# A graph attention kernel whose edge stage has TensorE's program written out, with the matmul groups in another order

### Which function is being tuned?

```python
ft = einsum('nhd,ed->nhe', h, W_fc)
a1, a2 = einsum('nhd,hd->nh', ft, attn_l), einsum('nhd,hd->nh', ft, attn_r)
e = leaky_relu(a1[src] + a2[dst], negative_slope=0.2)
ee = exp(e - segment_max(e, dst)[dst])
alpha = ee / segment_sum(ee, dst)[dst]
agg = segment_sum(alpha[:, :, None] * ft[src], dst)
res = einsum('nhd,ed->nhe', h, W_res)
out = layernorm(x + relu(res + agg), eps=1e-5)
```

### What was edited?

TensorE walks over all pairs with `walk_through`, which has no loop; the other engines keep `walk`. On TensorE the projection of the node rows and that of the sums stand together in `project`, and the score's destination part moves to stand with its source part, a step later. Groups of TensorE, ScalarE and VectorE change places to match.

```diff
--- before.py
+++ after.py
@@ -469,6 +469,10 @@
                 at_step[p] = start
             pair_of = {at: p for p, at in at_step.items()}
 
+            def walk_through(step):
+                for pos in range(-AHEAD, max(pair_of) + BEHIND + 1):
+                    step(lambda k=0: Pair(0, pair_of[pos + k]) if pos + k in pair_of else None)
+
             def walk(eng, step):
 
                 def at(pos):
@@ -604,7 +608,7 @@
                                                            passed_sums[b.level - 1][:, c, e0:e1], ident[:])
                             last.then_inc(sums_turned, 1)
 
-                    def project_node(b):
+                    def project(b):
                         hold(pe, res_set, b.n)
                         for c in range(C):
                             for i, j in QUARTERS:
@@ -612,8 +616,6 @@
                                 last = nc.tensor.matmul(proj[to, i, c, :], xdT[at, b.s, c * P + D * j:c * P + D * j + D],
                                                         w_res[at, at], start=(c == 0), stop=False)
                         last.then_inc(node_projected, 1)
-
-                    def project_sums(b):
                         hold(pe, aggT_set, b.n + 1)
                         for c in range(C):
                             for i, j in QUARTERS:
@@ -632,17 +634,14 @@
                                                             start=(m == 1 and k == 0), stop=(m == 0 and k == C // 2 - 1))
                         return last
 
-                    def score_dst(b):
+                    def score_pair(b):
                         wait(pe, score_set, b.p)
-                        pe.wait_ge(xdT_set, b.blks[-1].n + 1)
-                        score_part(b, 1, xdT, lambda e: e.s)
-
-                    def score_src(b):
                         if not b.level:
+                            pe.wait_ge(xdT_set, b.blks[-1].n + 1)
+                            score_part(b, 1, xdT, lambda e: e.s)
                             pe.wait_ge(xsT_set, b.blks[-1].n + 1)
                             last = score_part(b, 0, xsT, lambda e: e.i)
                         else:
-                            wait(pe, score_set, b.p)
                             for e in b.blks:
                                 pe.wait_ge(terms_in[e.s], 16 * ((e.n - LEVELS[0]) // R + 1))
                             for q in range(2):
@@ -677,33 +676,28 @@
                         a, b = (now.blks + [None])[:2] if now else (None, None)
                         la, lb = (later.blks + [None])[:2] if later else (None, None)
                         if a:
-                            project_node(a)
                             sum_by_node(a)
                         if soon:
-                            score_src(soon)
+                            score_pair(soon)
                         if la:
                             turn_dst(la)
                         if a:
-                            project_sums(a)
+                            project(a)
                         if la:
                             turn_src(la)
+                        if soon:
+                            turn_weights(soon)
                         if b:
                             sum_by_node(b)
                         if soon:
-                            turn_weights(soon)
-                        if b:
-                            project_node(b)
+                            denominators(soon)
                         if lb:
                             turn_dst(lb)
-                        if soon:
-                            denominators(soon)
                         if b:
-                            project_sums(b)
-                        if later and not later.level:
-                            score_dst(later)
+                            project(b)
                         if lb:
                             turn_src(lb)
-                    walk(pe, step)
+                    walk_through(step)
 
                 @block.scalar
                 def _(act):
@@ -739,10 +733,10 @@
                         now, soon, later, before = pair(), pair(1), pair(2), pair(-1)
                         if soon and soon.w > 1:
                             take_src(soon.blks[1])
+                        if now:
+                            take_sums(now.blks[0])
                         if before and before.w > 1:
                             square(before.blks[1])
-                        if now:
-                            take_sums(now.blks[0])
                         if later:
                             take_dst(later.blks[0])
                         if soon:
@@ -753,10 +747,10 @@
                             take_src(later.blks[0])
                         if now and now.w > 1:
                             take_sums(now.blks[1])
+                        if now:
+                            square(now.blks[0])
                         if later and later.w > 1:
                             take_dst(later.blks[1])
-                        if now:
-                            square(now.blks[0])
                         if before and before.w > 1:
                             act.wait_ge(shift_set, before.p + 1)
                             e = before.blks[1]
@@ -882,27 +876,24 @@
 
                     def step(pair):
                         now, soon, before = pair(), pair(1), pair(-1)
-                        if now:
-                            weigh(now.blks[0])
-                        if soon:
-                            match(soon)
                         if now and now.w > 1:
                             weigh(now.blks[1])
                         if soon:
+                            match(soon)
                             soft_top(soon)
                         if before:
                             finish(before)
                         if now:
                             add_up(now.blks[0])
-                        if before:
-                            normalise(before)
                         if soon:
                             take_weights(soon)
                         if before:
+                            normalise(before)
                             nc.vector.tensor_copy(out_idx[:, before.slots], all_cols[:, before.pick(), 2]
                                                   ).then_inc(out_idx_set, 1)
                         if soon:
                             share(soon)
+                            weigh(soon.blks[0])
                         if b := pair(4):
                             nc.vector.tensor_copy(idx[:, b.slots, :], all_cols[:, b.pick(), :]).then_inc(idx_set, 1)
                         if now and now.w > 1:
```

### Where does the old version spend its time?

One profiled execution on the slowest core, in us unless ns is written; L12 is line 12 of the kernel. 1 busy time (PEld: TensorE's weight loads), 2 busy tenths in 40 slices (PEclk: granted clock), 3 DMA queues, 4 the chain that ended last, 5 costly groups with the idle time before them and its releaser, 6 DMA issues. The chain is left out here.

```text
span 2223.7 us, 96880 instructions
## 1 busy us (share of the span) xinstructions
PE 2031.2 (91%) x36512; PEld 1884.5 (85%) x36512; DVE 1439.0 (65%) x4233; ACT 1486.3 (67%) x2383; POOL 1074.0 (48%) x1500
## 2 busy tenths in 40 slices
PE   7999999999999959989989989988989989889995
PEld 7999999999999958878878877877878878778884
DVE  5777777777777746656656555555656656656663
ACT  5888888888888846655555555555555655645663
POOL 2444444444444444645545545545545545545552
PEclk9999999999999979989999999999999999999997
DMA  6999999999999974545555555555655656656641
GB/s 258 390 396 395 392 397 393 393 396 395 393 394 395 393 266 122 157 145 144 163 159 156 173 165 163 175 169 165 180 170 172 183 166 183 181 161 183 183 146 46
DMA packets 138602, 536.60 MB, mean 241 GB/s; under 512 B 23449, under 2 KB 51771, under 8 KB 138290
## 3 DMA queue, kind: packets, MB, share of 16 engines
q1 hardware_dynamic: 90290, 323.01, 40.8%
q0 software_dynamic: 48000, 208.62, 28.2%
HBM read 325.37 MB, written 232.78 MB: 251 GB/s over the span
## 5 line engine op out<-in xcount | busy, mean ns | idle before, releaser
L230 PE MATMUL psum<-w_res,xT 128*128 128x128 f32 x4704 | 590.4, 275 | 2.1 <-DVE res L283 2.0
L230 PEld LDWEIGHTS psum<-w_res,xT 128*128 128x128 f32 x4704 | 557.2, 192 | 2.5 <-issue 2.2
L283 DVE SCALAR_TENSOR_TENSOR res<-psum,xin 128x768 f32<-128x768 f32 x392 | 375.4, 958 | 180.4 <-PE psum L230 180.4
L258 ACT ACTIVATE junk<-res,negmean 128x768 f32<-128x768 f32 x392 | 367.4, 937 | 90.0 <-POOL negmean L341 89.8
L532 POOL DMA_INDIRECT xd<-in_x_dram,idx x201 | 233.0, 1159 | 354.7 <-DVE res L775 313.6
L341 POOL TENSOR_SCALAR negmean<-part 128x1 f32<-128x1 f32 x392 | 184.1, 470 | 411.7 <-DVE res L283 411.7
L714 ACT COPY aggT<-psum 128x768 f32<-128x768 f32 x201 | 160.8, 800 | 314.0 <-PE psum L578 314.0
L578 PE MATMUL psum<-same,y 128*128 128x128 f32 x2412 | 347.7, 299 | 1.6 <-issue 0.6
L241 PE MATMUL psum<-ident,xin 128*128 128x128 f32 x2352 | 322.0, 273 | 8.3 <-DMA xin<-in_x_dram 8.3
L578 PEld LDWEIGHTS psum<-same,y 128*128 128x128 f32 x2412 | 317.0, 209 | 11.6 <-DVE y L799 1.9
L266 ACT COPY xT<-psum 128x768 f32<-128x768 f32 x392 | 311.8, 795 | 9.0 <-PE psum L241 7.9
(11 more groups left out here) (88 smaller groups left out, 2695.7 us busy)
## 6 DMA issues: line engine op xcount, KB each, us to landing
xin<-in_x_dram SPq DMA_DIRECT2D x196, 768.0 KB, 7.3
out_dram<-res SPq DMA_DIRECT2D x195, 768.0 KB, 5.9
dst_row<-in_dst_rows_dram SPq DMA_DIRECT2D x100, 128.0 KB
apart<-apart_rows SPq DMA_DIRECT2D x402, 3.0 KB
xd<-in_x_dram,idx POOLq DMA_INDIRECT x201, 3.9
out_dram<-res,out_idx POOLq DMA_INDIRECT x201, 5.2
passed_terms<-wmd SPq DMA_DIRECT2D x200, 0.2 KB
xs<-in_x_dram,idx POOLq DMA_INDIRECT x196, 4.8
```

The costliest lines, as they stand in the source:

```text
L230: last = nc.tensor.matmul(ps[:, c * P:(c + 1) * P], xT[:, t % 2, c * P:(c + 1) * P], w_res[:], start=True, stop=True)
L258: nc.scalar.activation(junk[:, j, :], res[:, s, j, :], ACT.Square, bias=negmean[:, s, j, :], accum_out=ssq[:, s, j, :]).then_inc(ssq_ready, 1)
L283: nc.vector.scalar_tensor_tensor(out=res[:, s, j, :], in0=proj_ps(t), scalar=0.0, in1=xin[:, s, j, :], op0=ALU.max, op1=ALU.add, accum_out ...
```

### How long did it take before?

| | before |
|---|---|
| median of 3 runs | 2232.4 us (2231.89 to 2236.45) |
| profiled execution | 2225.52 us, span 2223.7 us |
| mean granted TensorE clock | 0.959 |
| TensorE matmul busy | 2031.2 us, 91% |
| VectorE / ScalarE / GpSimd busy | 65% / 67% / 48% |
| edge stage | from about 800 us of the span on |

### Did it help?

Change in run time: -8.4%.

The changed kernel takes 2045.66 us (median of 4 runs, 2043.2 to 2047.72) against 2232.14 us: ratio 0.9162, 95% interval 0.9144 to 0.9179, or 186 us less. The forecast was 2009 us.

The account below looks back on a forecast made before the run. The prediction took TensorE to bound the edge stage. From 2232 us it took 164 for the loop's turns and 69 for the new order, and added 10 for instruction breaks: 2009 us, range 1975 to 2060.

Parts of the forecast that it names:

- The turns of the loop: TensorE in the edge stage: one turn per three pairs costs 5.6 us; writing its program out removes 29, 164 us.
- The other engines' loops: The other engines keep their loops but idle several us per pair, so a short turn of theirs should hide.
- The new order: TensorE's edge stage: fewer tile-shape changes and no short xdT wait save 0.7 us per pair, 69 us over 98 pairs.
- The slack of VectorE and ScalarE: Both engines have a few tenths of slack at each handover in the new order, making that saving less certain.
- The breaks: TensorE's straight-line code stops now and then for want of instructions, adding 0.1 us per pair, 10 us.

### Why was the prediction right in its direction and 37 us too low?

The main cause of the 186 us is that TensorE, which sets the pace of the edge stage, no longer stands still at the turns of its loop of three pairs, the jumps back to its start, and needs less time between them. It shows in the pair of blocks: 13.79 us in the mean before, 11.85 after. Point by point:

**The turns of the loop, forecast at 164 us.** In the old loop TensorE stood still for 4.3 us at each jump back (119.2 us in 28, where the forecast counted 29), and the granted clock then fell to its lower level, 1.2 GHz, for some microseconds: it was 0.50 from 1535 to 1541 us, behind one turn, with 12 weight loads in 2.63 us instead of 1.42. The Trainium skill, "Runtime: NRT & Kernel Launch", section "Instruction fetch mechanics", says that a taken branch breaks the fetching ahead of instructions; the standstill at each turn, with nothing to wait for in the profile and nine instruction packets moved for each pass, agrees. Writing out TensorE's program alone, in the old order, gave 144 us. Some 20 us were lost again to waits that the turns had covered, for y, the weighted source rows, above all (13.6 us), and to a few breaks in the supply of instructions (9.5 us).

**The other engines' loops, forecast to hide.** They do: the changed kernel's waits of TensorE name neither VectorE nor ScalarE.

**The new order, forecast at 0.7 us per pair, 69 us.** An undisturbed pair fell from 11.81 to 10.99 us, 0.82 us or 80 us over 98 pairs. The timeline prints pauses over 0.15 us, and there are fewer: those of an old pair sum to 0.97 us (0.20, 0.17, 0.20, 0.17, and 0.23 for the copy of xdT, the turned destination rows), those of a new one to 0.54 (0.20, 0.17, 0.17). That is 0.43 of the 0.82 us. With the shorter gaps that the view leaves out, all gaps between the groups are 1.52 us in the old pair from 1506.99 us and 0.81 us in the new one from 1453.05 us. The Trainium skill, "TensorEngine Tiling (Array Packing)", section "Key Properties", says that changing the tiling mode drains TensorE; the pauses at changes of tile shape agree. With the projections of the node rows and of the sums parted again, the undisturbed pair took 12.02 us and the kernel 2115.6.

**The slack of VectorE and ScalarE, forecast as a few tenths.** It holds only because their orders were changed too. With the old ones under TensorE's new order the kernel took 2218.5 us, as TensorE waited 1.87 us per pair for y. TensorE's order by itself would have thrown away the written-out program's gain.

**The breaks, forecast at 0.1 us per pair, 10 us: this is the step that failed.** The forecast named the mechanism, straight-line code stopping now and then for want of instructions, but sized it from a single break of 0.88 us in the old order. Measured, breaks inside a group of weight loads cost 0.50 us per pair and those that fell on a group's start some 0.08 more (7 us in 85 pairs): 57 us over 98 pairs. All 59 end 1.2 to 1.6 us after a packet of instructions has landed, while such packets come 5.0 us apart in the mean. They lie whole multiples of about 125 weight loads apart; with as many matmuls, that is some 250 instructions, and waits besides. The same page and section of the Trainium skill say that instructions are refilled in blocks of 256 by a DMA queue, and that crossing a block's boundary is mostly hidden. The spacing agrees; the hiding is incomplete here, with 59 stops in a stretch of 203 packets.

**What the forecast put at nothing.** Weight loads of the projection of the sums run slower in the new order even where they do not stop: beyond their best time, 0.80 us for 48 loads, they lose 0.28 us per pair, some 27 us over 98 pairs. With the projections parted the median was 0.79 us. Why they are slower stays open.

Per pair the measured terms add up. Before, the mean lay 13.79 - 11.81 = 1.98 us above the least pair, nearly all of it for the turns; the least pair fell by 0.82 us; the new program loses 11.85 - 10.99 = 0.86 us above its least pair, 0.58 in breaks and 0.28 in the slower loads. That leaves 1.94 us a pair. The forecast's terms, with the order and the breaks as measured, also come near the 186 us gained, 164 + 80 - 57 = 187 us, but in part by luck: the slower loads are missing from that sum, the turns were worth 1.98 x 87 = 172 us rather than 164, and some 12 us were gained at the two ends of the edge stage. With all of these the sum is 172 + 80 - 57 - 27 + 12 = 180 us, where the profiled executions differ by 181.

What makes a packet of instructions late is only partly settled. The written-out program in the old order broke for 0.11 us per pair, and the new one with the other engines in their old orders, at 13.64 us a pair, for 0.08: there a slower pace went with fewer breaks. With the scatter of the finished rows left out, which took the DMA engines' share from 0.67 to 0.56, it was 0.26, so row traffic seems to have a part; that run was taken once, and it also takes work off GpSimd. But with the projections parted it was 0.35 at 12.52 us a pair, more than the old order at 12.19, so neither the pace nor the side-by-side projections explain it alone.

The forecast added the loop's and the order's terms as if they were apart. They are not: alone they give 144 and 135 us, together 186. With the new order and the loop kept, 16 of the 28 jumps back already cost nothing; with the loop gone and the old order kept, TensorE met waits that the turns had covered.

### What carries over to other kernels?

Where one engine sets the pace and its loop body is long, look at what it does right after each turn: a standstill that nothing released, and a clock that fell because of it, are to be had back by writing out that engine alone. Then price the supply of instructions at the new pace, not the old, above all where many small matmuls follow one another. A new order on the engine that sets the pace is worth only what its suppliers' orders allow: time the moment at which each operand comes against the moment at which it is now wanted.

### What did the runs show of the hardware that was not expected?

With the new order and the loop kept, only 12 of the 28 jumps back stood still (5.0 us each); the other 16 passed with no pause at all, in the same program, and the instruction queue moved 0 to 2 packets in the pass of the loop behind such a jump, against 7 to 9 behind one that stood still. With the old order every jump stood still. What decides it was not tried.

Breaks in the supply of instructions fall on a grid of about 125 weight loads in the changed kernel, each ends 1.2 to 1.6 us after a packet of 16,384 bytes of instructions has landed, and they shrink from 0.50 to 0.26 us per pair when 768 KB per pair of row traffic is taken away.
